# Skip term in the head, one rounding step behind the scan, and state 11's input turned instead of multiplied

## The edit

There are three parts. The skip term (D times u) is made by VectorE in the head, right behind the convolution, and no longer by ScalarE late in the scan; TensorE adds it first into the bank of the sum and no longer ahead of the third product from the end. GpSimd's second piece, piece 6, had its first step ahead of the products of the last states; now all three steps stand behind the scan, and ScalarE makes its magnitudes in a later slot. State 11 leaves the diagonal matrices: ScalarE scales its input into the first of the three buffers again, and TensorE turns it.

```diff
-DIAG_G = (1, 2, 3, 4), (6, 8), (10, 11, 12), (13, 14, 15)
+DIAG_G = (1, 2, 3, 4), (6, 8), (10, 12), (13, 14, 15)
...
         def scaled_du(n):
-            return (sp[:, 0], sp[:, 1], sp[:, 2])[SCALED.index(n)]
+            return sp[:, SCALED.index(n) % 3]
...
         # gpsimd
                 g.wait_ge(sem["p_last"], 1)
-                rounding_step(6, 1)
-                rounding_step(6, 2)
+                rounded(6)
                 rounded(7)
                 rounded(8)
...
-            def pieces():
-                yield T["scan"] + T["d"] * 12.2 + 1
-                rounding_step(6, 0)
...
         # scalar
             def scaled(n):
                 a.wait_ge(sem["duT"], 2)
+                if SCALED.index(n) >= 3:
+
+                    a.wait_ge(sem["dbu"], SCALED[SCALED.index(n) - 3])
                 for t in range(T2):
                     a.activation(scaled_du(n)[:, t, :], duT[:, t, :], ACT.Copy, scale=bt[:, t, n:n + 1])...
...
-                yield at(12.3)
+                yield at(NS + 0.1)
                 magnitude(6)
...
-            def constants():
-                yield T["scan"] + T["d"] * 12.7
-                for e in range(2):
-                    a.activation(ud[:, e, :], u_sb[:, e, L - OWN:], ACT.Copy, scale=vec[:, V_D + e:V_D + e + 1])...
...
         # vector, behind the taps of the convolution
+                for e in range(2):
+                    v.wait_ge(sem["u"], e + 1)
+                    v.tensor_scalar(ud[:, e, :], u_sb[:, e, L - OWN:], vec[:, V_D + e:V_D + e + 1], None, ALU.mult)...
...
         # tensor
                         if k == NS - 3:
-                            pe.wait_ge(sem["ud"], 2)
-                            pe.matmul(ps[:, YB, 0:D], ident, flat(ud), start=False, stop=False)
...
+                        if k == 0:
+                            pe.wait_ge(sem["ud"], 2)
+                            pe.matmul(ps[:, YB, 0:D], ident, flat(ud), start=True, stop=False)
...
-                        pe.matmul(ps[:, YB, 0:D], ident, flat(pb[:, k % PBS]), start=(k == 0), ...
+                        pe.matmul(ps[:, YB, 0:D], ident, flat(pb[:, k % PBS]), start=False, ...
```

More of the change, by code:

```diff
@@ L447, in gate_of_z @@
                 g.tensor_tensor(zg[:, :, :], zh[:, :, :], zt[:, :, :], ALU.mult).then_inc(sem["zg"], 1)
-            def pieces():
-                yield T["scan"] + T["d"] * 12.2 + 1
-                rounding_step(6, 0)
-            together(main(), later_diagonals(), gate_of_z(), pieces())
+            together(main(), later_diagonals(), gate_of_z())
         @block.scalar
@@ L681, in gate_of_z @@
                 a.activation(zt[:, :, :], zl[:, :, :], ACT.Exp, scale=-1.0).then_inc(sem["zsig"], 1)
-            def constants():
-                yield T["scan"] + T["d"] * 12.7
-                for e in range(2):
-                    a.activation(ud[:, e, :], u_sb[:, e, L - OWN:], ACT.Copy, scale=vec[:, V_D + e:V_D + e + 1]).then_inc(sem["ud"], 1)
             def keys():
@@ L697, in keys @@
                 a.activation(flat(kr[:, :, :]), flat(kr[:, :, :]), ACT.Exp, scale=-0.5).then_inc(sem["krstd"], 1)
-            together(main(), magnitudes(), gate_of_z(), constants(), keys())
+            together(main(), magnitudes(), gate_of_z(), keys())
         @block.vector
@@ L724, in main @@
                         tap(e, s)
+                for e in range(2):
+                    v.wait_ge(sem["u"], e + 1)
+                    v.tensor_scalar(ud[:, e, :], u_sb[:, e, L - OWN:], vec[:, V_D + e:V_D + e + 1], None, ALU.mult).then_inc(sem["ud"], 1)
                 for e in range(2):
@@ L1034, in main @@
                             pe.wait_ge(sem["p"], k + 1)
-                        pe.matmul(ps[:, YB, 0:D], ident, flat(pb[:, k % PBS]), start=(k == 0), stop=(k == NS - 1)).then_inc(sem["yacc"], 1)
+                        pe.matmul(ps[:, YB, 0:D], ident, flat(pb[:, k % PBS]), start=False, stop=(k == NS - 1)).then_inc(sem["yacc"], 1)
                 yield T["y"] + 1
```

## What the kernel has to compute

```python
# selective scan: x is the convolved, gated input (u below)
def step(state, inp):
    d, b, c, u = inp
    dA = jnp.exp(d[..., None] * A)
    state = state * dA + (d * u)[..., None] * b[:, None, :]
    y = jnp.einsum('bdn,bn->bd', state, c)
    return (state, y)
...
y = y + D[None, :, None] * x          # the skip term
y = y * silu(z)
...
# feed-forward: weights rounded to float8 before use
wq = w.astype(jnp.float8_e4m3fn).astype(x.dtype)
gate = jax.nn.silu(_quantized_matmul(x, gate_w, gate_scale))
up = _quantized_matmul(x, up_w, up_scale)
return _quantized_matmul(gate * up, down_w, down_scale)
```

## The kernel as it stood

| what | value |
|---|---|
| time, median of 3 runs | 103.22 us (101.6 to 104.56) |
| the profiled execution's own time | 101.39 us |
| its span, from first to last instruction | 99.3 us on the page, 98.8 to 99.5 over the cores |
| granted TensorE clock | 0.999 to 1.000 |
| busy: TensorE, VectorE, ScalarE, GpSimd | 92%, 59%, 61%, 51% of the span |
| scans, L768 | 15, 1208 ns each, 1.2 us idle before them in all |
| decays, L605 | 30, 500 ns each, 0.2 us idle before them |
| products with C on GpSimd, L375 | 15, 734 ns each |
| VectorE idle before L727 in the head | 1.29 us |

### Its profile

How to read it: one execution, slowest core, us unless ns; L and a number is a source line. 1 busy time by engine, 2 the same in 40 slices (tenths; PEclk the granted TensorE clock), 3 DMA queues, 4 the chain that set the end, 5 groups by cost and what they waited for, 6 DMA issues and landing times.

```text
span 99.3 us, 1952 instructions; the slowest of 8 cores (98.8 to 99.5 us)
## 1 busy us (share of the span) xinstructions
PE 91.2 (92%) x722; PEld 75.8 (76%) x722; DVE 58.6 (59%) x119; ACT 60.6 (61%) x147; POOL 50.8 (51%) x68
## 2 busy tenths in 40 slices
PE   5999998899999999789999899867999999999980
PEld 4777776688988997578999899556998656777860
DVE  1008489999997999499942604792295584302110
ACT  0517998999999999659854337016856424415400
POOL 7100799998999859899999770810000200000000
PEclk9999999999999999999999999999999999999999
DMA  2979922699999999960000000000000000000001
GB/s 49 301 194 316 307 107 73 212 342 276 310 327 313 330 330 322 364 226 12 0 0 0 7 0 0 0 0 7 0 7 0 0 0 0 0 0 0 0 0 53
DMA packets 2936, 11.87 MB, mean 119 GB/s; under 512 B 344, under 2 KB 872, under 8 KB 2544
## 3 DMA queue, kind: packets, MB, share of 16 engines
q1 hardware_dynamic: 2624, 11.41, 36.4%
q10 hardware_dynamic: 304, 0.35, 1.1%
HBM read 11.62 MB, written 0.14 MB: 118 GB/s over the span
## 4 chain that ended last, share of the span: by engine, by line
PE 66%; POOL 17%; DVE 6%; issue 5%; ACT 3%; DVEq 0%; POOLq 0%
PE ps L1203 12%; PE ps L1191 6%; POOL diag L418 6%; PE ps L1044 6%; PE ps L925 5%; PE ps L1035 4%; PE ps L1137 4%; PE ps L1016 4%; POOL pb L375 4%; PE ps L1062 3%; PE ps L1125 2%; DVE mxf L822 2%; PE ps L1144 2%; POOL sp_m L364 2%; PE ps L1094 2%
## 5 line engine op out<-in xcount | busy, mean ns | idle before, releaser
L768 DVE TENSOR_TENSOR_SCAN hb<-dA,ps 128x512 f32<-128x512 f32 x15 | 17.5, 1208 | 1.2 <-PE ps L1016 0.6
L1016 PEld LDWEIGHTS ps<-diag,duT 128*128 128x128 f32 x96 | 12.2, 192 | 1.6 <-ACT duT L609 0.7
L605 ACT ACTIVATE dA<-dt_sb,negA 128x255 f32<-128x255 f32 x30 | 13.1, 500 | 0.2 <-DVE hb L768 0.2
L1203 PE MATMUL ps<-w13s,bT 128*128 128x352 f32 (+1 forms) x40 | 13.0, 465 | 0.0
L1016 PE MATMUL ps<-diag,duT 128*128 128x128 f32 x96 | 12.4, 276 | 0.5 <-ACT duT L609 0.5
L375 POOL TENSOR_TENSOR pb<-hb,csb 128x256 f32<-128x256 f32 x15 | 10.7, 734 | 1.5 <-DVE hb L768 1.4
L1203 PEld LDWEIGHTS ps<-w13s,bT 128*128 128x128 f32 x40 | 7.2, 190 | 3.6 <-DVE xmean L899 0.5
L339 POOL TENSOR_SCALAR mags<-mags 128x512 f32<-128x512 f32 x4 | 6.0, 1488 | 7.6 <-ACT mags L638 7.6
L1035 PE MATMUL ps<-pb,cst 128*128 128x256 f32 x32 | 9.4, 387 | 0.0
L589 ACT ACTIVATE raw_gu<-ps,r 128x176 f32<-128x176 f32 x10 | 4.1, 407 | 7.9 <-PE ps L1203 7.9
L876 DVE SCALAR_TENSOR_TENSOR csb<-ps,rt,raw_gu 128x176 f32<-128x176 f32 x8 | 3.1, 398 | 7.3 <-ACT raw_gu L589 7.3
(11 more groups left out here) (232 smaller groups left out, 200.3 us busy)
## 6 DMA issues: line engine op xcount, KB each, us to landing
w13s<-in_w SPq DMA_DIRECT2D x2, 1764.0 KB, 18.5
w2s<-in_w SPq DMA_DIRECT2D x1, 1792.0 KB, 25.1
raw_gu<-in_w_gu SPq DMA_DIRECT2D x3, 512.0 KB, 9.1
raw_dn<-in_w_dn SPq DMA_DIRECT2D x1, 768.0 KB, 10.7
csb<-c_rows SPq DMA_DIRECT2D x1, 704.0 KB, 7.6
wo<-in_w_o SPq DMA_DIRECT2D x1, 512.0 KB, 11.6
con<-in_cons SPq DMA_DIRECT2D x1, 406.0 KB, 9.2
csb<-c_rows SPq DMA_DIRECT2D x1, 320.0 KB, 5.7
```

The costliest lines, as they stand in the source:

```text
L605: a.activation(dA[:, n % 3, e, 1:L], dt_sb[:, e, 1:L], ACT.Exp, scale=negA[:, e, n:n + 1]).then_inc(sem["dA"], 1)
L768: v.tensor_tensor_scan(flat(hb[:, n % 3]), flat(dA[:, n % 3]), ps[:, input_bank(n), :], 0.0, ALU.mult, ALU.add).then_inc(sem["h"], 1)
L1016: mm = pe.matmul(to, duT[:, t, e * P:e * P + P], diag[:, t, DIAG.index(n), :], start=True, stop=True)
L1203: mm = pe.matmul(ps[:, GB[g % NG], 0:w], bT[:, k, :], w13s[:, k, o:o + w], start=(k == 0), stop=(k == K2 - 1))
```

## Measured

Run time went up by 2.1%.

The changed kernel takes 104.13 us (median of 4 runs, 103.59 to 104.35) against 102.72 us for the kernel before (median of 4 runs, 101.6 to 104.56). The ratio is 1.0211, with a 95% interval from 1.0148 to 1.0274. The medians of all runs differ by 1.4%. So the kernel became slower, by 1.5 to 2.7% by this interval, where no change was forecast. Whether it is over 2% is not settled. The profiled execution took 104.34 us; its slowest core has a span of 102.4 us, where the slowest before had 99.3 to 99.5.

The account below looks back on a forecast made before the run. TensorE was taken to end last at the scan's end and in the feed-forward, GpSimd close beside it. 0.4 us won, then lost to GpSimd, sum +0.2 us: 103.4 us, no change that can be told, range 101.7 to 104.5.

Parts of the forecast that it names:

- TensorE's skip product, 0.43 us late in the scan, leaves the path: End of scan: moving the product to the first state clears 0.43 us of TensorE backlog; gated output about 0.4 us earlier.
- VectorE's two small products cost nothing in the head: Head: VectorE's two small products for the skip term fall into its 1.29 us of idle time.
- ScalarE's 0.91 us for state 11 mostly hides, with 0.1 to 0.2 us coming through: Scan: 0.91 us ahead of the decays of states 9 and 10, which had some slack; 0.1 to 0.2 us comes through.
- The rival that all 0.91 us reaches the scans: Scan: GpSimd's pieces start 0.91 us later, down projection waits over 1 us; 104.6 us; slower by over 2% had chance 0.05.
- GpSimd's three pieces end 12.5 us after it is released and hold the down projection: Behind the scan: pieces run from about 40.95 to 53.5; down projection wants the last at 53.0, ends 54.4, not 54.19.
- the clock stays up: TensorE's granted clock: the prediction says nothing of it and gives it no size or chance.

## Afterwards

### Why the prediction was wrong

The prediction was 103.4 us and no change: 0.4 us won at the end of the scan and lost again to GpSimd, 0.2 us slower in all. It measured 2.1% slower. That the median of 104.13 us is one that the kernel before could have had too, with its runs from 101.6 to 104.56, owes to that spread and not to the working.

**Main cause.** All three parts of the change lengthen the work before the second layer norm, together by 1.27 us: from scan 1, the first full-width scan, to that norm a core took 35.89 us before and 37.16 us after. This lateness then moves the attention stage to a time at which TensorE's clock falls on more of the cores, each time for another 0.9 or 2.0 us, and the kernel takes as long as its slowest core. Parts put back or made alone split the 1.27 us: with state 11 back among the diagonal matrices the stretch was 0.47 us shorter, with GpSimd's piece back in the scan 0.59 us shorter. The kernel before with only that piece moved was 0.47 us longer. What is left, some 0.2 to 0.3 us, is the skip term's move. In the scan alone the steps are plain: from scan 1 to the last product 19.96 us before, 20.24 with nothing but two idle instructions added on VectorE, 20.26 with the skip term and GpSimd's piece moved, 20.74 with state 11 turned as well. Over all timed runs the mean span of a core was 99.14 and 99.37 us before (two sessions) and 100.97 us after, 1.6 to 1.8 us more. The stretch gives 1.27 us of it. The clock gives about 0.5, at 0.9 us for a core with a mean clock of 0.983 and 2.0 us for one at 0.966: (18 x 0.9 + 5 x 2.0) / 32 = 0.8 us per core after, (28 x 0.9 + 4 x 2.0) / 96 = 0.35 us before.

- **That TensorE's skip product, 0.43 us late in the scan, leaves the path.** Right for the changed kernel: the gated output began 1.33 us after the last product and not 1.63. It took both moves, as with GpSimd's first rounding step left in the scan it began at 1.51 us, behind GpSimd's late products. And it is worth nothing here. With GpSimd's three pieces behind the scan, last product to norm takes 16.41 us with the skip product late and 16.42 us with it early.
- **That VectorE's two small products cost nothing in the head.** This step failed. They do fit the idle time there: they take 0.85 us and leave 0.47. But two more instructions ahead of the scans shift VectorE's stream: a bubble of 0.42 us at the 60th instruction of the stream lies before scan 10 now. That place was scan 11's in the kernel before, where scan 10 was still running and hid it; scan 10 is one that VectorE waits for. The kernel before with two idle memsets added, and nothing else, had scan 10 start at 32.07 and not 31.66 us.
- **That ScalarE's 0.91 us for state 11 mostly hides, with 0.1 to 0.2 us coming through.** The mechanism was right and the size wrong: this term measured 0.48 us, with state 11 among the diagonal matrices and without. The slack that was put between the decays and the scans had no row to show it. The decays of state 9 come late too, and scan 9, which had no wait, waits 0.74 us where the rows of C land early. The rival that all 0.91 us reaches the scans did not come about either.
- **That GpSimd's three pieces end 12.5 us after it is released and hold the down projection.** Right in kind: they took 41.37 to 53.88 us. The term was mis-sized: the last eight matmuls, alone behind the wait, took 1.16 us and not 0.9. Last product to norm grew by 0.49 us where 0.1 us was forecast. Against core 3 of the kernel before, on whose rows the forecast rests and which had 16.05 us there, it grew by 0.37, which is the 0.1 and the 0.26 of the last third.
- **That the clock stays up.** This was not argued at all, since all cores before had run at 1.00. It was the largest single step on the slowest core: 45.1 us from the norm to the end, against 43.1. This step failed too, on five of the eight profiled cores.

The clock, as the rows show it. TensorE on core 0 of the changed kernel (stretch, length, busy us, granted clock, DMA share, GB/s):

```profile
50.00:55.00 5.00, 4.48 (x40) 1.00 0.00 0
55.00:60.00 5.00, 4.65 (x40) 1.00 0.02 3
60.00:65.00 5.00, 4.74 (x48) 0.89 0.00 0
65.00:70.00 5.00, 4.53 (x40) 0.50 0.00 0
70.00:75.00 5.00, 4.48 (x124) 0.93 0.01 3
```

Core 2 of the same execution:

```profile
55.00:60.00 5.00, 4.65 (x42) 1.00 0.01 3
60.00:65.00 5.00, 4.08 (x47) 1.00 0.00 0
65.00:70.00 5.00, 4.01 (x80) 1.00 0.01 3
```

TensorE's work on core 0 around the fall (start us, us):

```profile
60.67 1.84 PE L1092 MATMUL ps<-con,wo 128*128 128x1 f32 x16
62.50 1.15 PE L1102 MATMUL ps<-kT,qT 32*128 32x256 f32 x16
63.58 0.73 PE L1148 MATMUL ps<-gbv,con 128*128 128x1 f32 x4
64.56 2.09 PE L1102 MATMUL ps<-kT,qT 32*128 32x256 f32 x16 [0.26 <-ACT negm L560]
```

Core 0 fell to half, 1.2 of 2.4 GHz, at 63.9 us, while TensorE was busy with products of one column and short scores, and its scores took 2.09 us instead of 1.15. Core 2 did the same work with the clock up. The Trainium skill says in "TensorE: Matmul & The Clock Gate", section "What's actually happening", that the clock gate's trace events know only these two levels; the traces here agree, with every clock record at 1.00 or 0.50. A value between, as 0.89 above, is the mean of a stretch in which the clock changed.

What tells the cores apart is when the stage comes. In 64 profiled cores of eight kernels, 52 have the clock's rise in their trace. In the attention stage the clock fell on 28 of these, and on 27 of them 58.0 us after that rise. All 27 had begun the norm 50.30 to 51.50 us after it. The 24 that kept their clock had begun it earlier (46.6 to 50.1, on the core at 46.6 counted from a second rise) or later (51.7 to 52.6). The 28th to fall had its clock rise twice in the head. The kernel before had it at 48.75 to 49.22 on all eight profiled cores, over a microsecond too early to fall; the change made the stretch 1.27 us longer and put five of eight cores among those that fall. A third of the timed cores of the kernel before had a low clock all the same; the timed runs have no trace, so whether those cores came later behind their clock's rise is not shown. The share of cores with a low clock (a mean under 0.993, which a fall in the head gives too) over all timed runs follows the added time, roughly, and not the gap. The mean span of the timed cores, over that of the kernel before in the same session, follows it more closely (for the changed kernel, over both sessions' means):

| kernel | scan 1 to norm, us | timed cores with a low clock | mean span over the kernel before's, us |
|---|---|---|---|
| before | 35.89 | 32 of 96, 35 of 104 | |
| before, two more on VectorE | 36.06 | 26 of 80 | 0.18 |
| before, GpSimd's piece moved alone | 36.36 | 21 of 40 | 0.63 |
| changed, the piece put back | 36.57 | 36 of 72 | 0.78 |
| changed, state 11 put back | 36.69 | 18 of 32 | 1.13 |
| changed, the gap filled | 37.15 | 20 of 32 | 1.49 |
| changed | 37.16 | 23 of 32 | 1.6 to 1.8 |
| before, TensorE work added | 37.48 | 21 of 32 | 2.31 |

The gap itself, TensorE's 0.52 us of waiting ahead of the last third of the down projection, is innocent. With zero products in it the clock fell on 20 of 32 timed cores against 23 of 32, and with 1.6 us of TensorE's busy work added to the kernel before, where nothing waits more, 21 of 32 cores were low. In that last kernel, four of the five profiled cores that fell had the norm 50.9 to 51.4 us behind the rise, and the three that did not had it at 51.8 to 52.4, as the rule from the six kernels before it said. Why the fall comes at just that distance from the rise stays open; no run took the one-column products out of the stage.

### What to carry to other kernels

An engine's spare time is not the same as spare time of the path: before work is moved to it, look at what it does next for the engine that sets the end, here ScalarE's decays for the next two scans and GpSimd's pieces for the down projection, and add up to the last wait. A change of one or two per cent should be read in stretches inside a core, and the granted clock of every core looked at first, since a stage that moves by a microsecond can meet another clock. Where an instruction starts late though all its waits have ended, try idle instructions ahead of it before the work is blamed.

### What the runs showed of the hardware that was not expected

- A bubble of 0.42 us has a fixed place in VectorE's stream. By the trace's records of the sequencer's waits, the instruction before which it lies starts 0.46 us after its last wait ended, where others start 0.04 us after. Its place in the kernels with two more instructions is the 60th VectorE instruction in the trace, waits of the sequencer counted. In the kernel before that is scan 11, which started 0.48 us after its wait ended, right behind scan 10. The Trainium skill says in "Runtime: NRT & Kernel Launch", section "Instruction fetch mechanics", that the stream is fetched in blocks and that crossing a boundary costs one DMA tail-bump, mostly hidden. A bubble at a fixed place would fit that; no run here shows that the fetch is its cause, and in the kernel with two idle instructions no packet of the instruction queues moved on core 0 between 28.2 and 36.4 us, with the bubble at 31.6 to 32.1.
- The clock fell under work, not in idle time: on core 0 TensorE had no idle time noted between 57.3 and 64.3 us, and the clock fell at 63.9. Where it fell, the kernel from the second layer norm on took 43.9 to 44.3 or 45.1 to 45.3 us, where it stayed up 43.1 to 43.3 (44.2 on one core).
- A late clock's rise belongs to this too: the clock of one core of the changed kernel rose twice in its head, at 5.65 and 12.47 us, with the clock at half between 9.06 and 12.47 us, after an input that landed at 7.98 us; this core began scan 1 at 21.95 us, 1.9 to 3.3 us behind the others.
